# Attention pieces of a distance-attention kernel joined at seven places a stage, and routing weights spread in two 64-column halves

**Profiler page.** How to read it: one execution, slowest core, us unless ns; L and a number is a source line. 1 busy time by engine, 2 the same in 40 slices (tenths; PEclk the granted TensorE clock), 3 DMA queues, 4 the chain that set the end, 5 groups by cost and what they waited for, 6 DMA issues and landing times.

```text
span 629.1 us, 21769 instructions
## 1 busy us (share of the span) xinstructions
PE 618.5 (98%) x9757; PEld 365.1 (58%) x9757; DVE 556.0 (88%) x1073; ACT 536.4 (85%) x805; POOL 19.9 (3%) x26
## 2 busy tenths in 40 slices
PE   7999999999999999999999999999999999999997
PEld 7655655655556555655556555665566555664553
DVE  6989899999997799989997899998997799889653
ACT  3999969987999689977999689968999599986672
POOL 2010001000100000000100000001000000001000
PEclk9999999999999999999999999999999999999999
DMA  6000000000000000000000000000000000000001
GB/s 229 3 3 2 2 3 2 2 2 3 2 3 1 2 3 3 3 2 3 2 3 2 2 3 2 2 2 3 2 2 2 2 3 3 2 2 3 1 2 34
DMA packets 3644, 5.50 MB, mean 9 GB/s; under 512 B 2400, under 2 KB 2912, under 8 KB 3424
## 3 DMA queue, kind: packets, MB, share of 16 engines
q1 hardware_dynamic: 2832, 2.72, 1.4%
q10 hardware_dynamic: 720, 1.41, 0.7%
HBM read 3.60 MB, written 0.52 MB: 7 GB/s over the span
## 4 chain that ended last, share of the span: by engine, by line
PE 89%; DVE 8%; DMA 2%; issue 1%; ACT 0%; ACTq 0%; POOL 0%; DVEq 0%
PE ps L1215 65%; PE ps L1255 5%; DVE D L372 5%; PE ps L1243 3%; PE ps L1185 3%; PE ps L1193 3%; DMA const<-cols 2%; PE ps L1235 1%; PE ps L1205 1%; PE ps L1361 1%; PE ps L1311 1%; PE ps L1325 1%; PE ps L1375 1%; PE ps L1198 1%; PE ps L1176 1%
## 5 line engine op out<-in xcount | busy, mean ns | idle before, releaser
L1215 PE MATMUL ps<-D,hot 128*32 128x256 f32 x8064 | 455.0, 380 | 1.4 <-DVE D L372 1.0
L1215 PEld LDWEIGHTS ps<-D,hot 128*32 128x32 f32 x8064 | 252.2, 110 | 187.0 <-issue 23.7
L371 ACT ACTIVATE D<-qn,neg_x 128x1024 f32<-128x1024 f32 x211 | 224.0, 1145 | 10.8 <-PE ps L1215 10.5
L371 ACT ACTIVATE D<-xc,neg_x 128x1024 f32<-128x1024 f32 x202 | 215.4, 1152 | 16.6 <-PE ps L1215 16.4
L372 DVE TENSOR_SCALAR D<-xc,neg_x 128x1024 f32<-128x1024 f32 x310 | 209.7, 750 | 1.8 <-PE ps L1215 1.2
L372 DVE TENSOR_SCALAR D<-qn,neg_x 128x1024 f32<-128x1024 f32 x301 | 203.4, 750 | 2.0 <-PE ps L1215 1.6
L432 ACT ACTIVATE A<-ps,neg_xw 128x128 f32<-128x128 f32 x128 | 44.9, 366 | 6.7 <-PE ps L1235 5.4
L821 DVE TENSOR_TENSOR V<-ps,row 128x512 f32<-128x512 f32 x32 | 20.6, 686 | 9.3 <-PE ps L1193 9.2
L432 ACT ACTIVATION_READ_ACCUMULATOR A<-ps,neg_xw 128x1 f32 x128 | 26.6, 208 | 0.0
L1255 PE MATMUL ps<-AT,V 128*64 128x128 f32 x256 | 26.4, 285 | 0.0
L780 DVE TENSOR_SCALAR xc<-ps,const,inv_wk 128x256 f32<-128x256 f32 x32 | 15.2, 538 | 11.9 <-PE ps L1185 6.0
(11 more groups left out here) (182 smaller groups left out, 332.4 us busy)
## 6 DMA issues: line engine op xcount, KB each, us to landing
const<-cols SPq DMA_DIRECT2D x1, 1099.0 KB, 11.3
const<-cols ACTq DMA_DIRECT2D x1, 640.0 KB, 9.8
xc<-x_t SPq DMA_DIRECT2D x1, 520.0 KB, 7.8
row<-rows ACTq DMA_DIRECT2D x1, 512.0 KB, 11.6
out<-D SPq DMA_DIRECT2D x4, 128.0 KB, 2.0
xc<-x_t SPq DMA_DIRECT2D x2, 130.0 KB, 2.6
xc<-x_t SPq DMA_DIRECT2D x1, 260.0 KB, 5.7
row<-rows ACTq DMA_DIRECT2D x1, 149.0 KB, 5.9
```

The costliest lines, as they stand in the source:

```text
L371: return nc.scalar.activation(dst, qn[S % 2][:, :, b, :], ACT.Relu, bias=minus_x)
L1215: ins = nc.tensor.matmul(R(S)[32 * g:32 * g + 32, hd, :], hot[:, hd, at:at + 32], D[:, n % SLOTS, g, hd * GC:(hd + 1) * GC], start=False, ...
```

**Starting point.**

- time, median of 3: 631.13 us
- the profiled execution: 631.03 us, its span 629.1 us
- TensorE (PE) busy: 618.5 us, 98%
- VectorE (DVE) busy: 556.0 us, 88%
- ScalarE (ACT) busy: 536.4 us, 85%
- granted TensorE clock: 1.00
- chain that ended last: PE 89%, DVE 8%

**Reference program.**

```python
x: (16, 256, 64)
h = prelu(instance_norm(depthwise_conv(x, 5 taps, stride 2)))     # (16, 128, 64)
# attention on xn = layernorm(h), 8 heads, width 64
v = (xn @ wqv_w.T + wqv_b).reshape(b, t, 24, 64); q, vf, vb = v[:, :, :8], v[:, :, 8:16], v[:, :, 16:]
k = xn[:, :, None, :] * wk
a = -sum_w |q[b,s,h,w] - k[b,t,h,w]| / 8
a = softmax(concat([a, 0], axis=1), axis=1)[:, :t]
o = (einsum('bsdh,bshw->bdhw', a, vf) + einsum('bdsh,bshw->bdhw', a, vb)).sum(2)
h = h + xn + (o * sigmoid(1.702 * o)) @ fanin_w.T + fanin_b
# mixture of 6 experts on layernorm(h): router of two layers, top 2, softmax of the two
h = h + sum over the 2 chosen of weight * expert(layernorm(h))    # three layers of 64x64
```

**Change tried.** In the stages from S = 1 on, the transposes and mixes stand after sets 4, 7, 8 and 11, where they stood after 2, 4, 5, 6, 7, 8, 9 and 11; the side work of set 6 goes to set 7, and the second projection of V from 12 to 13. In the last part the spreading product of each expert is written as two products of 64 columns each. Three VectorE steps of the normalisation (`affine(2, ...)`) move from stage 1 to stage 0, one of ScalarE's 4-piece sets from k = 4 to k = 0, and `router_parts(2)` ahead of `weigh(7)` and `finish(0)`.

```diff
         def act_pieces(S, k):
-            four = k in (...) if S == 0 else k in ((14,) if S == 1 else (4, 9, 14))
+            four = k in (...) if S == 0 else k in ((14,) if S == 1 else (0, 9, 14))
...
+                        if k == 12:
+                            affine(2, 0)
                         if k == 14:
                             conv_variance(2)
+                            affine(2, 1)
+                            affine(2, 2)
...
-                        if k == 14:
+                        if k == (14 if S + 1 == NG else 15):
                             save_v(S, 1, (side(S, 1), side(S, 2)), 0)
...
                     if S == 1:
                         if k == 0:
-                            affine(2, 0)
-                            affine(2, 1)
-                            affine(2, 2)
-                        if k == 1:
                             prelu(2, 0)
                             prelu(2, 1)
+                        if k == 1:
                             norm_stats(2)
                             norm_aggregate(2)
...
             router_weights(2)
+            router_parts(2)
             weigh(7)
             finish(0)
-            router_parts(2)
             weigh(8)
...
                 for j in range(2):
                     e = 2 * m + j
-                    ins = nc.tensor.matmul(spread_psum(u)[:, j * BG * T:(j + 1) * BG * T], pick_b[0:CK, e * P:(e + 1) * P],
-                                           cwT_b[0:CK, CHUNKS[c][0]:CHUNKS[c][1], :], start=(j == 0), stop=True,
-                                           skip_group_check=True)
+                    for i in range(BG):
+                        half = slice(C * i, C * i + C)
+                        ins = nc.tensor.matmul(spread_psum(u)[half, j * BG * T:(j + 1) * BG * T],
+                                               pick_b[0:CK, e * P + C * i:e * P + C * i + C],
+                                               cwT_b[0:CK, CHUNKS[c][0]:CHUNKS[c][1], :], start=(j == 0), stop=True,
+                                               skip_group_check=True, tile_position=(0, C * i))
...
-                        if k in (2, 4, 6, 8):
-                            transpose_a(S - 1, k // 2 - 1)
-                        if k in (5, 7, 9, 11):
-                            mix(S - 1, (k - 5) // 2)
+                        for j in {4: (0, 1), 7: (2,)}.get(k, ()):
+                            transpose_a(S - 1, j)
+                        for j in {7: (0, 1), 11: (2, 3)}.get(k, ()):
+                            mix(S - 1, j)
+                        if k == 7:
+                            pe.wait_ge(e_ready, 4 * S)
+                            ...
+                        if k == 8:
+                            ...
+                            transpose_a(S - 1, 3)
...
-                            if k == 12:
+                            if k == 13:
                                 pe.wait_ge(q_ready, 2 * (S + 1) + 4)
                                 project_v(S, 1, (side(S, 1), side(S, 2)))
...
-                        if k == 6:
-                            pe.wait_ge(e_ready, 4 * S)
-                            transpose_x(S // 2 + 2)
-                        if k == 7:
-                            pe.wait_ge(neg_x_ready[S // 2 + 2], 2)
```

More of the change, by code:

```diff
@@ L271, in act_pieces @@
         def act_pieces(S, k):
-            four = k in (1, 2, 4, 5, 7, 8, 10, 11, 13, 14) if S == 0 else k in ((14,) if S == 1 else (4, 9, 14))
+            four = k in (1, 2, 4, 5, 7, 8, 10, 11, 13, 14) if S == 0 else k in ((14,) if S == 1 else (0, 9, 14))
             return ((0, 1), (1, 1), (2, 1), (3, 1)) if four else ((0, 1), (2, 1), (3, 1))
@@ L1446, in _ @@
                     else:
-                        if k in (2, 4, 6, 8):
-                            transpose_a(S - 1, k // 2 - 1)
-                        if k in (5, 7, 9, 11):
-                            mix(S - 1, (k - 5) // 2)
+                        for j in {4: (0, 1), 7: (2,)}.get(k, ()):
[4 more added lines that the diff above has]
+                            pe.wait_ge(e_ready, 4 * S)
+                            if S in (1, 2, 4):
+                                transpose_x(S // 2 + 2)
+                            if S == 5:
+                                project_y(0)
+                            if S == 6:
+                                transpose_x2(0)
+                            if S == 7:
+                                router_second(0)
+                        if k == 8:
+                            if S in (1, 2, 4):
+                                pe.wait_ge(neg_x_ready[S // 2 + 2], 2)
+                            if S == 5:
+                                pe.wait_ge(h_ready[0], 1)
+                            if S == 6:
+                                pe.wait_ge(x2t_ready[0], 1)
+                            if S == 7:
+                                pe.wait_ge(logit_read[0], 1)
+                            transpose_a(S - 1, 3)
                         if S + 1 < NG:
@@ L1473, in _ @@
                             project_v(S, 0, (side(S, 0), side(S, 3)))
-                    if S in (1, 2, 4):
-                        if k == 6:
-                            pe.wait_ge(e_ready, 4 * S)
-                            transpose_x(S // 2 + 2)
-                        if k == 7:
-                            pe.wait_ge(neg_x_ready[S // 2 + 2], 2)
                     if S in (2, 4, 6) and k == 11:
                         weigh_x(S // 2 + 1)
[L1482 to L1487, removed]
-                    if S == 6:
[L1489 to L1493, removed]
+                    if S == 6:
                         if k == 10:
@@ L1497, in _ @@
                     if S == 7:
[L1498 to L1502, removed]
                         if k == 8:
```

**Outcome.** Run time stayed within half a per cent, up by 0.35%.

The changed kernel takes 633.99 us (median of 11 runs, 632.18 to 636.66), against 631.33 us for the kernel before in the same session (11 runs, 630.96 to 634.25). The ratio is 1.0035, interval 1.0018 to 1.0052: slower by 2.7 us where 9 us less were forecast. The profiled execution of the changed kernel took 636.66 us, 2.7 more than its median, and that of the kernel before 631.03, so the two traces lie further apart than the medians.

The account below looks back on a forecast made before the run. TensorE was taken to bound the kernel through all stages. From 631.1 us, 8.8 came off for fewer places and 1.0 for the tail, and 0.8 was added for waits: 622.1 us, range 619.5 to 626.5.

Parts of the forecast that it names:

- 34 places fewer give 8.8 us net: Stages 1 to 7: each place in the sets costs some 0.28 us beside its work; 9.5 us saved, 8.8 after inner borders.
- The border from transpose to mix: Inside a join, one new border in each of seven stages, put at about 0.1 us each.
- the saving counts in full as long as the makers follow: All stages: TensorE is busy 98% of the span, so its savings count in full; 0.8 us taken off for maker waits.
- The sentence on the other side: Sets 6 to 9: ScalarE's later start makes TensorE wait 1.5 us in each of seven stages, 632 us; slower given 0.06.
- the first copy now waits for set 4: ScalarE's first transpose copy waits for set 4, so it reaches set 6 with almost no lead; part of the 0.8 us.
- The 1.0 us for the last part: Tail: halves of twelve spreading products side by side save up to 0.2 us each, 1.5 counted, 1.0 on the path.

**Why the prediction was wrong.**

It forecast 622.1 us (619.5 to 626.5) and the kernel takes 633.99: slower by 2.7 us, not faster by 9. The main cause: TensorE waits 6.4 us more, in four stages, for ScalarE's copy of the third transpose ahead of the projection of Q, and 2.05 us for VectorE ahead of the last sets; behind two of these waits the granted clock is 0.50 in the profiled run, for 1.6 us lost each. In the two traces, counted from the same instruction on, the joins save 8.9 us and the new waits with the half clock cost 11.4. With that one copy moved one set earlier in ScalarE's program, and nothing else changed, the kernel took 626.65 us, the waits for the copy were gone, 1.0 us of waits for ScalarE's pieces had come in their place, and the granted clock stayed at 1.00 in its profiled run.

**That a place between the sets (a break in them for other products) costs 0.28 us beside its work, and that 34 places fewer give 8.8 us net: right in kind, and 0.9 us too much.** Net of waits and clock the seven stages save 7.9 us; stage 3, where nothing waits, fell from 69.30 to 68.04 us, close to the 1.3 that five places and one inner border give. The count was one too high, since the row sums of stage 6 keep their place. The border from transpose to mix costs 0.16 us where 0.1 was put. In stages 1, 2, 4, 5 and 6 the side work now follows a mix, where it followed a transpose of its own 128x128 shape, and that border was left out: stages 2, 4, 5 and 6 save 0.9 to 1.1 us each and not 1.3. Stage 1 saves 1.7, for a reason not found here. The Trainium skill says, in TensorEngine Tiling (Array Packing), Key Properties, that changing the tiling mode drains the engine; the trace agrees with a cost at the border between 32-column and wider products, 0.12 us in and 0.16 out, and it shows one inside a join as well, the 0.16 from transpose to mix.

**That the saving counts in full as long as the makers follow, with 0.8 us taken off for waits: here it failed.** In the profiled run the term was worth 8.2 us of new waits and 3.2 us of clock. The prediction followed ScalarE's pieces as far as set 6 and looked for the wait there; but ahead of the last two sets no wait for pieces was longer than 0.31 us. It did not follow the other things that TensorE waits for. The side work moves behind set 7, a transpose and two mixes; ScalarE copies it, makes the pieces of set 9 and then copies the transpose on which set 8's projection stands: 6.2 us of ScalarE's work against one set and a transpose on TensorE. Before the change the copy had been ready 2.0 us ahead of need. That the wait is 2.09 us with four pieces in set 9 and 1.05 with three, and absent where ScalarE has no side copy, fits the chain, and the run with the copy moved shows it.

**The sentence on the other side, ScalarE late at sets 6 to 9 for 1.5 us in each of seven stages, 632 us: near in kind and size, and given 6 in 100.** Measured were 1.05, 2.09, 2.09 and 1.14 us in four stages, in front of the projection behind set 8 and not in front of pieces.

**That the first copy now waits for set 4 and takes ScalarE's lead: right in kind, and at work where it wasn't sought.** It shows as soon as TensorE needs the exponentials early: with the side work put back behind set 6 the kernel took 629.69 us, and TensorE waited 0.75 us for them in each of the seven stages.

**The 1.0 us for the last part: the size came out, from two sources.** The last part is 1.0 us shorter net of the wait and the clock. With the spreading product whole again, on top of the side work behind set 6, it was 0.7 us longer; even so the last part was 0.4 us shorter than in the kernel before, which fits with the move of `router_parts` to an earlier place: a wait of 0.60 us for it is gone (that move was not run alone). But VectorE's 2.05 us wait at the start of this part was not foreseen. It came from the router's product moving behind set 7: VectorE stood for it 5.12 us in place of 1.65, and at the last set it had no lead to lose. With that product alone put back behind set 6 the wait was 0.16 us and the time 632.64 us.

**What to carry to other kernels.**

Joining pieces of work saved most of what was read for the borders, 7.9 of 8.8 us, but each piece that moves later starts a chain on the engine that reads it: follow it through that engine's own order to the next thing that the bounding engine waits for, and compare it with what that engine has left to do until then. Where the input of a copy is ready and stands behind other work in an in-order program, moving the copy is worth more than undoing the join: it gave 7 us here, and the joined kernel then beat the one before by 0.8%. Look also for readers of the first piece of a join, which now comes later: with the side work back behind set 6, ScalarE stood 2.14 us for the first transpose and TensorE 0.75 us for ScalarE in each stage.

**What the runs showed of the hardware that was not expected.**

- A wait of 2.09 us on TensorE was followed by 3.2 us at a granted clock of 0.50 (1.2 GHz), and another of 2.09 us, in the same run, was not; nor was one of 2.04 us at the last sets of the kernel with the copy moved, where one of 2.05 had been in the changed kernel. What decides between them is open here. The loss is 1.6 us each time, nearly as much as the wait. The mean granted clock was 1.00 in all 20 runs of the kernel before that were timed beside the variants, and 0.993 to 0.997 in the 11 of the changed kernel; with only the router's product put back it was 0.997 in eight of ten runs and 1.00 in two, so the same program can go either way.
- The first matmuls of each of the six profiled runs take twice the time of later ones of the same shape, and the moment at which this ends differs from run to run, with the same instructions: a pair of matmuls took 0.43 us until 13.4 us in the profiled run of the changed kernel, and 0.22 already at 8.4 us in that of the kernel before, though the column of the granted clock shows 1.00 there in both. The first `linear_part` began at 17.16, 18.80, 19.27, 20.13, 20.34 and 20.36 us in the six profiled runs. The Trainium skill, in TensorE: Matmul & The Clock Gate, Part 1, says that the default state is throttled and that activity releases it; the durations agree. This moves a time by up to 3.2 us, more than the change did, so the stage lengths are compared from that point on.
- Two 64-column products on the same 36 rows, side by side, took no longer than one of 128 columns. Where they stand in a row, twelve halves took 0.76 us to the next start (624.80 to 625.56 in the changed kernel) and six whole products 0.76 (619.11 to 619.87 in the kernel before). Between 64-column neighbours the next start came 0.14 us behind the halves (608.79 to 608.93) and 0.32 behind the whole product with its borders, but the products that followed the halves then took 0.81 us to the next start in place of 0.51.
